# First layer's output projection in the same block as its MLP and the attention, with statistics in four groups, inverse roots spread over steps, and three groups of images ahead of the recurrence

**Trace summary.** The page is one execution under the profiler, slowest core; times in us unless marked ns, Lnnn a source line. Parts: engine busy times, 40 slices in busy tenths (PEclk is TensorE's granted clock), DMA queues, the critical chain, the costliest instruction groups (busy, mean ns, idle before and its releaser), DMA issues. The chain is left out here.

```text
span 1058.9 us, 48906 instructions
## 1 busy us (share of the span) xinstructions
PE 967.3 (91%) x21430; PEld 709.5 (67%) x21430; DVE 579.7 (55%) x2280; ACT 470.4 (44%) x1448; POOL 289.7 (27%) x704
## 2 busy tenths in 40 slices
PE   4999989979999797899999999999999999887898
PEld 3999867757777575666666666666666666575566
DVE  5544573587777757445544554444555455575441
ACT  0212355567887546444444444344444444422153
POOL 1000021278888410111111111233333333310020
PEclk9999999999999898899999999999999999999999
DMA  6400000000000000000000000000000000032201
GB/s 228 125 1 1 1 24 1 2 2 2 3 2 3 2 1 1 17 22 27 21 27 22 22 27 21 27 21 22 27 22 27 16 5 4 4 103 41 41 16 45
DMA packets 21310, 27.14 MB, mean 26 GB/s; under 512 B 9807, under 2 KB 19273, under 8 KB 20969
## 3 DMA queue, kind: packets, MB, share of 16 engines
q1 hardware_dynamic: 17894, 20.85, 7.0%
q10 hardware_dynamic: 3204, 3.17, 1.2%
HBM read 20.66 MB, written 1.57 MB: 21 GB/s over the span
## 5 line engine op out<-in xcount | busy, mean ns | idle before, releaser
L1173 PE MATMUL bank<-gru_w,x_norm_t 128*16 128x96 f32 x4096 | 154.1, 247 | 0.0
L1283 ACT ACTIVATE scratch<-bank 128x96 f32<-128x96 f32 x256 | 64.3, 251 | 174.4 <-PE bank L1179 174.4
L1341 DVE TENSOR_TENSOR scratch<-scratch,bank 128x96 f32<-128x96 f32 x256 | 65.1, 254 | 139.9 <-ACT scratch L1283 139.9
L1179 PE MATMUL bank<-gru_w,scratch 128*16 128x96 f32 x4096 | 135.3, 249 | 0.7
L1179 PE MATMUL bank<-gru_w,work 128*16 128x96 f32 x4096 | 135.2, 249 | 0.0
L1179 PEld LDWEIGHTS bank<-gru_w,scratch 128*16 128x16 f32 x4096 | 74.2, 95 | 61.3 <-DVE scratch L1348 58.8
L1348 DVE TENSOR_TENSOR scratch<-bank,work 96x64 f32<-96x64 f32 x256 | 56.5, 221 | 103.3 <-PE bank L1225 103.3
L1219 PE MATMUL bank<-pick,scratch 128*32 128x64 f32 x1536 | 80.1, 231 | 27.7 <-DVE scratch L1341 17.9
L1219 PEld LDWEIGHTS bank<-pick,scratch 128*32 128x32 f32 x1536 | 38.7, 108 | 93.4 <-DVE scratch L1341 93.3
L1173 PEld LDWEIGHTS bank<-gru_w,x_norm_t 128*16 128x16 f32 x4096 | 95.5, 97 | 0.1
L1179 PEld LDWEIGHTS bank<-gru_w,work 128*16 128x16 f32 x4096 | 76.6, 96 | 25.2
(11 more groups left out here) (183 smaller groups left out, 1895.0 us busy)
## 6 DMA issues: line engine op xcount, KB each, us to landing
dead_early<-in_mix_full SPq DMA_DIRECT2D x36, 144.0 KB
arena<-in_x_nat ACTq DMA_DIRECT2D x4, 384.0 KB, 5.7
x<-in_x_win SPq DMA_DIRECT2D x1, 1536.0 KB
out_x<-x SPq DMA_DIRECT2D x8, 192.0 KB, 1.9
scratch<-in_mix_full SPq DMA_DIRECT2D x10, 144.0 KB
x_norm_t<-in_mix_full SPq DMA_DIRECT2D x10, 144.0 KB
work<-in_mix_full SPq DMA_DIRECT2D x8, 144.0 KB
dead_early<-in_gru_wih SPq DMA_DIRECT2D x2, 432.0 KB, 5.2
```

Of the source, the lines that this page charges most:

```text
L1173: pe.matmul(out[32 * c:32 * c + IMAGES, :], x_norm_t[:, s if c < 2 else TOK - 1 - s, :], gru_wx[:, c, gate * C:(gate + 1) * C], start=True ...
L1179: op = pe.matmul(out[32 * c:32 * c + IMAGES, :], state[:, c, :], gru_wh[:, c, gate * C:(gate + 1) * C], start=start, stop=stop, skip_group ...
L1283: act.activation(reset, R_PS, ACT.Sigmoid).then_inc(factors_ready, 1)
L1341: dve.tensor_tensor(gated, reset, N_PS, ALU.mult).then_inc(gated_ready, 1)
```

**Old kernel.**

| What | us |
|---|---|
| Executions, median (lowest to highest of three) | 1062.33 (1057.53 to 1062.93) |
| The profiled execution | 1060.9 |
| Its span in the profile | 1058.9 |
| TensorE busy, share of the span | 967.3 (91%) |
| VectorE busy | 579.7 (55%) |
| ScalarE busy | 470.4 (44%) |
| GpSimd busy | 289.7 (27%) |

**Computes.**

```python
# layer 0: depthwise convolution and moving averages, then
mixed = layernorm(mixed, on_g, on_b)              # over 192 channels
x = x + (mixed @ w_out + b_out)                   # output projection
h2 = layernorm(x, n2_g, n2_b)
x = x + (gelu(h2 @ w1 + b1) @ w2 + b2)            # 96 -> 384 -> 96
# layer 1: attention in windows of 8 x 8, 12 heads, then the same kind of MLP
x = x + proj(softmax(q k^T + bias) v)             # q, k, v of layernorm(x)
x = x + (gelu(layernorm(x) @ mlp_w1 + mlp_b1) @ mlp_w2 + mlp_b2)
# layer 2: four GRU chains over the 256 tokens of an image
xn = layernorm(x, ln_g, ln_b)                     # images turned to channels x tokens
# layer 3: 2-D FFT, mixing of frequencies, inverse FFT, MLP
```

**Patch.** The output projection loses its own block and becomes three helpers (`co_dve`, `co_act`, `co_pe`) that run first in the joined block. The statistics that m0 needs are finished in four groups of eight tiles between the pairs of the projection, with ScalarE's square root, in place of once for all 32 tiles after it; the first two steps of m0 follow within VectorE's and the other engines' projection programs. `finish_stats_alone` can be cut in four parts. The attention's second set of statistics (tiles 20 to 31) was finished in one go at step 10 and is now finished in parts at steps 5 to 8; m1's first set was tiles 0 to 23 in one go at step 34 and is now tiles 0 to 15 in parts at steps 26 to 29, with tiles 16 to 27 at step 37, and m1's steps stand one attention step earlier. The images for the recurrence are finished in three groups (12, 12 and 8 tiles) in place of four (16, 8, 4 and 4); the last uses ScalarE's square root, whose table is loaded ahead, and the second has the scaling of two images set between its operations. A copy of the attention's bias moves behind part of m0 on GpSimd, and the clearing of the attention's values waits until the projection has read `mixed`.

Cut to its core (`co_act` and `co_pe` hold the code that the steps of the block before held, for fixed k):

```diff
-def finish_stats_alone(dve, s, tiles, n, sem, base):
+def finish_stats_alone(dve, s, tiles, n, sem, base, parts=(0, 1, 2, 3), beside=None):
...
+    def wait(count):
+        if beside is not None:
+            beside(dve)
+        dve.wait_ge(sem, base + count)
...
+        if turn + 1 in parts:
+            wait(9 + 3 * turn)
+            dve.tensor_tensor(diff, root, root, ALU.mult).then_inc(sem, 1)
...
+    if 3 in parts:
+        dve.wait_ge(sem, base + 18)
...
-        with nc.Block() as block:
-            @block.sync
-            def _(sp):
-                sp.wait_ge(loaded["mlp"], counts["mlp"])
-
-            @block.vector
-            def _(dve):
...
-                keep_clock(pe, bank[7], zeros, 2)
+        co_groups, co_tiles = 4, TILES // 4
+
+        def co_dve(dve, k):
+
+            odd, live = k % 2, lambda lag: 0 <= k - lag < pairs
+            if live(0):
+                at_least(dve, co_turned, k - 1)
+                for h in range(2):
+                    t = k * 2 + h
+                    op = dve.tensor_scalar(mix_rows[:, odd, h, :], mixed[:, t, :], stats.mean[:, bass.ds(t, 1)],
+                                           stats.rstd[:, bass.ds(t, 1)], ALU.subtract, ALU.mult)
+                op.then_inc(co_rows_ready, 1)
+            if live(3):
+                i, j = k - 3, 1 - odd
+                dve.wait_ge(co_out_done, i + 1)
+                two = x[:, i * 2:i * 2 + 2, :]
+                dve.tensor_tensor(two, OUT_BANK[j][:, 0:2 * C].rearrange("p (t c) -> p t c", c=C), two, ALU.add)\
+                   .then_inc(co_added, 1)
+            if live(4):
+                i = k - 4
+                dve.wait_ge(co_added, i + 1)
+                for h in range(2):
+                    op = dve.bn_stats(stats.raw[:, i * 2 + h, :], x[:, i * 2 + h, :])
+                op.then_inc(co_measured, 1)
+
...
-        gn_finished = {6: (slice(0, 16), 0), 8: (slice(16, 24), 18), 9: (slice(24, 28), 36), 10: (slice(28, 32), 54)}
-        gn_scaled = {6: range(0, 4), 7: range(4, 8), 8: range(8, 12), 9: range(12, 14), 10: range(14, 16)}
-        gn_moved = {7: range(0, 4), 8: range(4, 8), 9: range(8, 12), 10: range(12, 16)}
-
-        def scale_images(dve, n):
-
-            if n in gn_finished:
-                tiles, base = gn_finished[n]
-                dve.wait_ge(m1["measured"], tiles.stop // 4)
-                finish_stats_alone(dve, stats, tiles, C, gn_stats, base)
-            for i in gn_scaled.get(n, ()):
+        gn_var, gn_dev = sem("gn_var"), sem("gn_dev")
+        gn_scaled = {6: range(0, 3), 7: range(3, 4), 9: range(6, 10), 10: range(10, 12)}
+        gn_moved = {6: range(0, 2), 7: range(2, 4), 8: range(4, 6), 9: range(6, 10), 10: range(10, 16)}
+        gn_last = slice(24, 32)
...
+        def finish_images(dve, n):
+
+            if n == 5:
+                dve.wait_ge(m1["measured"], 3)
+                finish_stats_alone(dve, stats, slice(0, 12), C, gn_stats, 0)
+            if n == 8:
+                halves = iter([(i, h) for i in (4, 5) for h in range(HALVES)])
+
+                def one_half(dve):
+                    for i, h in itertools.islice(halves, 1):
+                        op = scale_half(dve, i, h)
+                        if h:
+                            op.then_inc(normed_ready, 1)
+
+                dve.wait_ge(m1["measured"], 6)
+                finish_stats_alone(dve, stats, slice(12, 24), C, gn_stats, 18, beside=one_half)
+            if n == 10:
+                dve.wait_ge(m1["measured"], quads)
+                finish_group_start(dve, stats, gn_last, C, 36, gn_stats, gn_var)
+                finish_group_end(dve, stats, gn_last, 36, gn_stats, gn_dev, 0)
+                scale_images(dve, range(12, 16))
...
+                if i == 12:
+                    act.wait_ge(gn_var, 1)
+                    act.activation(stats.tmp[:, 3, gn_last], stats.tmp[:, 1, gn_last], ACT.Sqrt).then_inc(gn_dev, 1)
...
-        m1_finished = {34: (slice(0, 24), 0), 37: (slice(24, 28), 18), 40: (slice(28, 32), 36)}
-        m0 = mlp_steps("m0", 0, x, N2_G, N2_B, bank[0:1], bank[5:8], bank[4:5])
-        m0_in_front = {0: range(0, 9), 2: (9,), 3: (10,)}
-        m0_sum, m0_var, m0_dev = sem("m0_sum"), sem("m0_var"), sem("m0_dev")
+        m1_finished = {26 + part: (slice(0, 16), 0, (part,)) for part in range(4)}
+        m1_finished |= {37: (slice(16, 28), 18, (0, 1, 2, 3)), 40: (slice(28, 32), 36, (0, 1, 2, 3))}
+        m0 = mlp_steps("m0", 0, x, N2_G, N2_B, bank[0:1], bank[5:8], bank[4:5], first_waits={
+            ("turn", 0): ((co_cols_ready, pairs), (loaded["mlp"], counts["mlp"])),
+            ("cols", 0): ((co_out_done, pairs - 1), (loaded["mlp"], counts["mlp"])), ("cols", 1): ((co_out_done, pairs),)})
+        m0_in_front = {0: range(2, 9), 2: (9,), 3: (10,)}
         at_first, at_rest = slice(0, 20), slice(20, 32)
...
+            if 0 in parts:
+                dve.wait_ge(m0["measured"], tiles.stop // 4)
+            finish_stats_alone(dve, stats, tiles, C, s_sum, base, parts)
+            if 3 in parts:
+                dve.scalar_tensor_tensor(offset[:, tiles], stats.mean[:, tiles], -1.0, stats.rstd[:, tiles], ALU.mult, ALU.mult)\
+                   .then_inc(offset_ready, 1)
...
-        m1_behind = {35: (0,), 36: (1,), 37: (2,), 39: (3,), 40: range(4, quads + 3)}
+        m1_behind = {34: (0,), 35: (1,), 36: (2,), 38: (3,), 39: (4,), 40: range(5, quads + 3)}
...
+                sp.wait_ge(co_rows_ready, pairs)
...
-                pool.wait_ge(loaded["attn"], counts["attn"])
-                pool.tensor_copy(bias[:, :, :], bias_raw[:, :, :].rearrange("p m h -> p h m")).then_inc(prepared, 1)
+                pool.wait_ge(loaded["mlp"], counts["mlp"])
+                m0["pool"](pool, 0)
+                m0["pool"](pool, 1)
...
+                        if n == quads // 2:
+                            pool.wait_ge(loaded["attn"], counts["attn"])
+                            pool.tensor_copy(bias[:, :, :], bias_raw[:, :, :].rearrange("p m h -> p h m")).then_inc(prepared, 1)
...
+                finish_stats_vector(dve, stats, INNER, co_sum, co_var, co_dev)
+                for k in range(pairs + 4):
+                    co_dve(dve, k)
+                    group, part = divmod(k - 7, 4)
+                    if group >= 0 and part == 0:
+                        dve.wait_ge(co_measured, 4 * (group + 1))
+                        finish_group_start(dve, stats, slice(group * co_tiles, (group + 1) * co_tiles), C, 7 * group, g_sum, g_var)
+                    if 0 <= group < co_groups - 1 and part == 1:
+                        finish_group_end(dve, stats, slice(group * co_tiles, (group + 1) * co_tiles), 7 * group, g_sum, g_dev, group)
+                    if k == pairs + 1:
+                        m0["dve"](dve, 0)
+                        m0["dve"](dve, 1)
+                finish_group_end(dve, stats, slice((co_groups - 1) * co_tiles, TILES), 7 * (co_groups - 1), g_sum, g_dev, co_groups - 1)
+                dve.wait_ge(co_cols_ready, pairs)
                 dve.memset(QK_BANK[:, 0:2 * P], 0.0).then_inc(cleared, 1)
-                finish_stats_vector(dve, stats, C, m0_sum, m0_var, m0_dev)
...
-                    if k == 10:
-                        finish_tiles(dve, at_rest, 18)
+                    if 5 <= k < 9:
+                        finish_tiles(dve, at_rest, 18, (k - 5,))
...
-                        tiles, base = m1_finished[k]
-                        dve.wait_ge(rows_ready, TILES)
+                        tiles, base, parts = m1_finished[k]
+                        dve.wait_ge(rows_ready, min(tiles.stop, TILES))
                         dve.wait_ge(measured, tiles.stop)
-                        finish_stats_alone(dve, stats, tiles, C, m1_stats, base)
+                        finish_stats_alone(dve, stats, tiles, C, m1_stats, base, parts)
                     for n in m1_behind.get(k, ()):
+                        scale_images(dve, gn_scaled.get(n, ()))
                         m1["dve"](dve, n)
-                        scale_images(dve, n)
+                        finish_images(dve, n)
...
-                finish_stats_scalar(act, stats, m0_var, m0_dev)
+                finish_stats_scalar(act, stats, co_var, co_dev)
+                for k in range(pairs + 1):
+                    if k in (8, 12, 16):
+                        group = k // 4 - 2
+                        tiles = slice(group * co_tiles, (group + 1) * co_tiles)
+                        act.wait_ge(g_var, group + 1)
+                        act.activation(stats.tmp[:, 3, tiles], stats.tmp[:, 1, tiles], ACT.Sqrt).then_inc(g_dev, 1)
+                    co_act(act, k)
+                m0["act"](act, 0)
+                m0["act"](act, 1)
+                act.wait_ge(g_var, co_groups)
+                tiles = slice((co_groups - 1) * co_tiles, TILES)
+                act.activation(stats.tmp[:, 3, tiles], stats.tmp[:, 1, tiles], ACT.Sqrt).then_inc(g_dev, 1)
                 act.preload_act_table(ACT.Gelu)
...
```

(111 more changed lines are left out.)

**Predicted.** It took TensorE to bound the MLPs and to stand still at three places waiting for VectorE's statistics. Gains of 3.5 + 3.5 + 1.5 + 2.3, about 11 us, gave 1051 us, range 1045 to 1058.

**After the run.** Slower: a run takes 0.54% more time than it did.

| | us |
|---|---|
| Before, median of 20 executions | 1064.91 |
| After, median of 20 executions | 1068.72 |
| Ratio of after to before, 95% interval | 1.0054 [1.0035, 1.0074] |
| The profiled execution after, its span | 1069.0, 1066.9 |

A forecast was written before the change was run, and what follows sets the result against it.

The forecast's parts named there:

- The join: Between the projection and m0's first up-projection: 3.5 of 8.5 us won, after 3 to 4 us of delay on VectorE.
- The finish taken out of the attention's end: At the attention's drain, the finish for 24 tiles taken out: saves about 6 us, 3.5 us net of parts elsewhere.
- The same work as parts at steps 26 to 29: In the attention's steady steps, whose gaps are short: 2.5 us of the drain's saving come back as cost.
- the sign of it: At attention step 10, the finish's first operation alone took 1.26 us; the finish was to move to steps with more slack.
- The set of step 10 moved to steps 5 to 8: In the attention, the finish at step 10 moves to steps with more slack: about 1.5 us won.
- The images: From m1's last projection to the last image placed: 7.7 us in place of 10.0, so 2.3 us won.
- strongest rival: VectorE's groups stretch projection and attention steps by the stalls' worth, m1's end gets a wait: about 1065 us; slower 0.05.

**Why the prediction was wrong.**

The prediction was 1051 us, faster by 1%, from four gains of 3.5, 3.5, 1.5 and 2.3 us; the kernel went from 1064.91 to 1068.72 us, a ratio of 1.0054 [1.0035, 1.0074]. In what follows, m0 and m1 are the MLPs of layers 0 and 1, a set of statistics is finished by 18 small dependent VectorE operations, and positions are counted from the projection's first scaling in one profiled execution of each kernel.

**The main cause is the cutting of VectorE's statistics into parts beside GpSimd.** Each attention step has three GpSimd operations of 1.47, 1.47 and 1.04 us. A small VectorE operation between tiles in SBUF (two inputs there, or a scaling by a constant) that meets one of them ends only when it ends, with an exception named at the end: 1.26, 1.40 and 0.96 us, where the same operations took 0.16 to 0.17 us once GpSimd's were cut to one element in these four steps, a kernel that leaves that work out and began the recurrence 10.8 us earlier. A set in one go pays this once, since GpSimd soon has to wait for VectorE itself: 4.9 us over the steady steps at step 26. In four parts it pays at every step: 11.4 us at steps 26 to 29. With the two sets put back in one piece (m1's at step 26, the attention's at step 10 as before) and the same number of operations, the recurrence began 9.7 us earlier and the kernel took 1057.99 us, 0.9950 [0.9921, 0.9978] of before. This price is why the change as a whole is slower: without it the same change was faster than the kernel before.

Point by point:

- **The join (right, under-sized).** It was to win 3.5 us, after 3 to 4 us of delay by the groups of statistics on VectorE. It won 5.4 us at m0's first addition in the change: from its first scaling to the start of its last matmuls the projection grew by 1.0 us only (22.6 to 23.6). So the delay was the term that was over-estimated. With the join alone the kernel took 1060.34 us, 0.9975 [0.9949, 1.0002] of before, which the times alone do not tell from 1, and m0 came 4.0 us earlier, with the lower clock at m0's start.
- **The finish taken out of the attention's end (right).** It was to save about 6 us. From the attention's addition of tile 21 to m1's sixth addition the change gained 7.6 us on the kernel before; m1's earlier steps are in that number, and no run parts the two.
- **The same work as parts at steps 26 to 29 (the step that failed).** It was put at 2.5 us for short gaps of VectorE in the steady loop; it cost 11.4. The gap of 0.9 us in a steady step nearly holds a part's own 0.6 to 1.0 us, as the steps of 4.43 to 4.64 us show once GpSimd's operations were cut to one element, but not the waits for GpSimd. The prediction had noted the sign of it, an operation of 1.26 us on 12 elements at step 10, and took it for a lack of slack in that step, not for a price of every meeting with GpSimd. The number of operations hardly matters: the parts with seven and with five cost 3.0 us each and those with three 2.6 and 2.7.
- **The set of step 10 moved to steps 5 to 8 (wrong side).** It was to win 1.5 us and lost 3.2. The trace shows the same mechanism: beside GpSimd single operations of the parts took 0.95 to 1.47 us, where others took 0.11 to 0.18. With this set whole again at step 10, the attention's tile 1 was added 3.2 us earlier; what the step and what the cutting is worth was not run apart.
- **The images (right at the end, wrong in sum).** It was to win 2.3 us. Behind m1's last projection 2.5 us were indeed won, 10.0 to 7.5. But images 4 and 5 are now transposed before m1's last four tiles are multiplied up, and their scaling waits for statistics that are finished only after an addition just made: TensorE stood for 2.53 us and then ran six matmuls in 5.33 us at the lower clock, in place of 2.74. In sum the images lost 3.1 us. With their order of before the recurrence began 3.5 us earlier, and the kernel took 1.0030 [1.0003, 1.0057] of before, which overlaps the change's 1.0054 [1.0035, 1.0074]: this loss is read from the traces, where the wait and the slow matmuls stand in all three kernels traced with the new order and in none of the three with the old one, and not from the times.

Added up to the recurrence, with the 0.2 us lost between the attention's tiles 1 and 17: -5.4 (join) + 3.2 (steps 5 to 8) + 0.2 + 11.4 (steps 26 to 29) - 7.6 (end of the attention) + 3.1 (images) = 4.9 us, against 3.8 us between the medians and 5.8 us by the ratio.

The prediction had named this way as its strongest rival: groups of statistics that stretch the projection and the attention's steady steps, and a wait at m1's end, for about 1065 us. It gave a slower kernel a chance of 0.05. The attention's steps and the wait came so; the projection grew by 1.0 us only. The whole sets and the old order of the images together were not run.

The Trainium skill, SBUF — State Buffer, section "Who interferes with whom", says that a VectorE instruction with two SBUF inputs contends with a GpSimd instruction that reads SBUF, that constant scalings can do so in a two-port mode, that reductions on this chip do not, and that the later of the two to issue blocks until the other is done. The traces agree: the ends coincide within 0.04 us, and the reduction kept its 0.94 us beside GpSimd. One operation that slipped through, told below, does not fit by its recorded start.

**What to carry to other kernels.**

Before spreading small VectorE operations over the steps of a loop, look at what GpSimd does in each step: here the price of a part was near the GpSimd time that it met (4 us, less 1 us of slack), not its own, so one block that starves GpSimd can be cheaper than four parts. Judge it by the longest duration of such an operation in the trace, against the shortest of the same operation. And when transposes are put between matmuls, ask when their input is ready: a wait of TensorE costs itself and, where the clock fell, 2.4 to 2.6 us more here over the six matmuls behind it (5.18 and 5.33 us in place of 2.74, after waits of 1.10 and 2.53 us).

**What the runs showed of the hardware.**

- One operation slips through as GpSimd passes from one operation to the next: between two stretched ones of 1.02 and 1.46 us, VectorE's L156 started 0.01 us after GpSimd's L831, by the recorded starts, and took 0.17 us. With the set in one piece the same operation did the same at step 26.
- Not stretched beside GpSimd were VectorE's reductions (0.94 us), its statistics (0.26 us) and the operations that read PSUM (0.68 us for 512 elements).
- With GpSimd's three operations shortened to about 0.2 us, and a part of the statistics on VectorE in each, four of the attention's steps took 4.43 to 4.64 us, about the steady 4.51. Whether GpSimd's 4 us bound the loop where no part stands in it was not run.
- The same instructions with the same wait of 1.10 us before them ran at the lower clock in the execution of one kernel (six matmuls in 5.18 us, granted clock 0.50) and at the higher in those of four others (2.74 us; 1.00 in the changed kernel).
